# Feed-forward: one ScalarE eviction over three adjacent PSUM banks, second bias and residual addition on GpSimd

### What is the reference?

```python
q_mul = lambda x: _float_quantize(x, 5, 2)      # 8-bit float
q_acc = lambda x: _float_quantize(x, 5, 10)     # 16-bit float
def _qlinear(x, W, b):
    y = q_acc(jnp.einsum('bsk,nk->bsn', q_mul(x), q_mul(W)))
    return q_acc(y + q_mul(b))
h = jax.nn.relu(_qlinear(x, W1, b1))            # 96 -> 384
y = _qlinear(h, W2, b2)                         # 384 -> 96
...
t = t + _L2_ffn_ref(_ln_t(t), ...)              # layer 2, then attention
...
t = t + _L3_ffn_ref(_ln_t(t), ...)              # layer 3, the output
```

### What does the change do?

The three `ff1` banks of a chunk are placed side by side, banks 0 to 2 for even and 3 to 5 for odd chunks; `ff2` is in bank 6 in layer 2, and in banks 6 and 7 by turns in layer 3. One ScalarE instruction copies all three banks. VectorE waits for that one copy before the first of its three bias instructions. The second bias and the residual addition go to GpSimd, behind its rounding of the following chunk.

```diff
+class Placed(Banks):
+    def __init__(self, pairs):
+        used = [0] * BANKS
+        self.at = {}
+        for key, bank in pairs:
+            self.at[key] = (bank, used[bank])
+            used[bank] += 1
...
 def ffn_products(norm_follows):
-    keys = [("ff1", c, i) for c in range(2) for i in range(NFT)]
+    def first(c):
+        return [(("ff1", c), NFT * (c % 2))]
+    pairs = first(0) + first(1)
     for c in range(NCH):
         if c + 2 < NCH:
-            keys += [("ff1", c + 2, i) for i in range(NFT)]
-        keys += [("ff2", c)]
+            pairs += first(c + 2)
+        pairs += [(("ff2", c), 2 * NFT if norm_follows else 2 * NFT + c % 2)]
     if norm_follows:
-        keys += [key for stage, c in NORM_AFTER if stage != "last" for key in norm_keys(stage, c)]
+        keys = [key for stage, c in NORM_AFTER if stage != "last" for key in norm_keys(stage, c)]
+        pairs += [(key, i % (2 * NFT)) for i, key in enumerate(keys)] + [("gram", 2 * NFT + 1)]
...
+        def wide(c):
+            first = banks[("ff1", c)][0]
+            return s.psum[:, first:first + NFT, 0:CH]
...
             @block.gpsimd
             def _(pool):
-                for c in range(NCH):
-                    pool.wait_ge(act1_ready, NFT * c + on_pool.stop)
-                    if c >= 2:
-                        full(pool, ("ff2", c - 2))
-                    nc.gpsimd.tensor_copy(hq[c % 2][:, on_pool, :], act1[c % 2][:, on_pool, :],
-                                          saturate=False).then_inc(hq_pool, 1)
+                for c in range(NCH + 1):
+                    if c < NCH:
+                        pool.wait_ge(act1_ready, NFT * c + on_pool.stop)
+                        if c >= 2:
+                            full(pool, ("ff2", c - 2))
+                        nc.gpsimd.tensor_copy(hq[c % 2][:, on_pool, :], act1[c % 2][:, on_pool, :],
+                                              saturate=False).then_inc(hq_pool, 1)
+                    if c:
+                        d = c - 1
+                        moved(pool, ("ff2", d))
+                        if d >= 2:
+                            pool.wait_ge(added, d - 1)
+                        nc.gpsimd.tensor_scalar(out2[d % 2][:, :], sum2[d % 2][:, :], b2[:, 0:1], None,
+                                                ALU.add).then_inc(out2_ready, 1)
+                        pool.wait_ge(out2_ready, d + 1)
+                        at = slice(d * CH, (d + 1) * CH)
+                        nc.gpsimd.tensor_tensor(x[:, at], x[:, at], out2[d % 2][:, :], ALU.add).then_inc(added, 1)
...
                 def round1(c):
-                    for i in range(NFT):
-                        full(act, ("ff1", c, i))
-                        if c >= 2:
-                            act.wait_ge(act1_ready, NFT * (c - 2) + i + 1)
-                        nc.scalar.activation(sum1[c % 2][:, i, :], ps(("ff1", c, i))[:, 0:CH],
-                                             ACT.Copy).then_inc(emptied(("ff1", c, i)), 1)
+                    full(act, ("ff1", c))
+                    if c >= 2:
+                        act.wait_ge(act1_ready, NFT * (c - 1))
+                    nc.scalar.activation(sum1[c % 2][:, :, :], wide(c), ACT.Copy).then_inc(emptied(("ff1", c)), 1)
...
                 def bias1(c):
+                    moved(dve, ("ff1", c))
                     for i in range(NFT):
-                        moved(dve, ("ff1", c, i))
...
                     if c + 1 < NCH:
                         bias1(c + 1)
-                    if c:
-                        d = c - 1
-                        moved(dve, ("ff2", d))
-                        if d >= 2:
-                            dve.wait_ge(added, d - 1)
-                        nc.vector.tensor_scalar(out2[d % 2][:, :], sum2[d % 2][:, :], b2[:, 0:1], None,
-                                                ALU.add).then_inc(out2_ready, 1)
-                        dve.wait_ge(out2_ready, d + 1)
-                        at = slice(d * CH, (d + 1) * CH)
-                        nc.vector.tensor_tensor(x[:, at], x[:, at], out2[d % 2][:, :], ALU.add).then_inc(added, 1)
```

More of the change, by code:

```diff
@@ L103, in __getitem__ @@
         return self.at[key]
+class Placed(Banks):
[5 more added lines that the diff above has]
+            used[bank] += 1
+        assert len(self.at) == len(pairs)
 class Shared:
@@ L1682, in ffn_products @@
 def ffn_products(norm_follows):
-    keys = [("ff1", c, i) for c in range(2) for i in range(NFT)]
+    def first(c):
+        return [(("ff1", c), NFT * (c % 2))]
+    pairs = first(0) + first(1)
     for c in range(NCH):
         if c + 2 < NCH:
-            keys += [("ff1", c + 2, i) for i in range(NFT)]
-        keys += [("ff2", c)]
+            pairs += first(c + 2)
+        pairs += [(("ff2", c), 2 * NFT if norm_follows else 2 * NFT + c % 2)]
     if norm_follows:
-        keys += [key for stage, c in NORM_AFTER if stage != "last" for key in norm_keys(stage, c)]
-    return keys
+        keys = [key for stage, c in NORM_AFTER if stage != "last" for key in norm_keys(stage, c)]
+        pairs += [(key, i % (2 * NFT)) for i, key in enumerate(keys)] + [("gram", 2 * NFT + 1)]
+    return pairs
 def ffn(nc, s, layer, x_out=None):
@@ L1697, in ffn @@
     x = s.x_cols if norm_follows else s.x
-    banks = Banks(ffn_products(norm_follows), alone=("gram",) if norm_follows else ())
+    banks = Placed(ffn_products(norm_follows))
     take, full, moved, ps, filled, emptied = make_waits(s, banks)
@@ L1730, in _ @@
             def _(pool):
-                for c in range(NCH):
-                    pool.wait_ge(act1_ready, NFT * c + on_pool.stop)
-                    if c >= 2:
-                        full(pool, ("ff2", c - 2))
-                    nc.gpsimd.tensor_copy(hq[c % 2][:, on_pool, :], act1[c % 2][:, on_pool, :],
-                                          saturate=False).then_inc(hq_pool, 1)
+                for c in range(NCH + 1):
[15 more added lines that the diff above has]
+                        nc.gpsimd.tensor_tensor(x[:, at], x[:, at], out2[d % 2][:, :], ALU.add).then_inc(added, 1)
+                pool.wait_ge(added, NCH)
                 pool.wait_ge(hq_pool, NCH)
@@ L1741, in ff1 @@
                 def ff1(c):
+                    take(pe, ("ff1", c))
                     for i in range(NFT):
[L1743 to L1746, removed]
+                        last = nc.tensor.matmul(wide(c)[:, i, :], w1[:, 128 * i:128 * (i + 1)],
+                                                xq[:, c * CH:(c + 1) * CH], start=True, stop=True)
+                    last.then_inc(filled(("ff1", c)), 1)
                 for c in range(2):
```

### Where does the old version spend its time?

How to read it: one execution, slowest core, us unless ns; L and a number is a source line. 1 busy time by engine, 2 the same in 40 slices (tenths; PEclk the granted TensorE clock), 3 DMA queues, 4 the chain that set the end, 5 groups by cost and what they waited for, 6 DMA issues and landing times. The chain is left out here.

```text
span 584.2 us, 7567 instructions; the slowest of 8 cores (573.9 to 584.2 us)
## 1 busy us (share of the span) xinstructions
PE 493.9 (85%) x2737; PEld 365.7 (63%) x2737; DVE 303.6 (52%) x802; ACT 191.0 (33%) x417; POOL 52.6 (9%) x43
## 2 busy tenths in 40 slices
PE   3999989999999775989994869988998995677964
PEld 1697877687986341487972457758997763264521
DVE  3798799646734525323140844403410454873756
ACT  4313002212021112441130643312240137872685
POOL 6202140000000000630000030000000000200011
PEclk9999989999999886966698859999997996866566
DMA  8600004330734421599107002467956720000002
GB/s 250 220 1 1 0 1 116 99 104 4 210 106 130 136 53 47 151 297 337 49 7 159 2 0 108 163 185 169 261 203 141 137 55 1 1 2 0 2 0 83
DMA packets 36168, 58.31 MB, mean 100 GB/s; under 512 B 2196, under 2 KB 31044, under 8 KB 35204
## 3 DMA queue, kind: packets, MB, share of 16 engines
q1 hardware_dynamic: 28196, 47.51, 28.4%
q10 hardware_dynamic: 7936, 10.32, 6.8%
HBM read 35.57 MB, written 22.25 MB: 99 GB/s over the span
## 5 line engine op out<-in xcount | busy, mean ns | idle before, releaser
L497 PE MATMUL psum<-stream_high,wconv_high 128*98 128x392 f32 (+1 forms) x248 | 81.2, 327 | 0.0
L497 PE MATMUL psum<-stream_low,wconv_high 128*98 128x392 f32 (+1 forms) x248 | 80.1, 323 | 0.0
L497 PE MATMUL psum<-stream_high,wconv_low 128*98 128x392 f32 (+1 forms) x248 | 80.0, 323 | 0.0
L145 PE MATMUL psum<-small_consts 128*128 128x320 f32 x122 | 40.3, 484 | 10.0 <-DMA small_consts<-small_in 10.0
L1344 ACT ACTIVATE xt<-psum,shift,rstd 112x96 f32<-112x96 f32 x112 | 39.2, 435 | 21.1 <-DVE shift L1371 21.0
L538 PE MATMUL psum<-band,vt 112*32 112x336 f32 (+6 forms) x312 | 40.5, 647 | 6.5 <-DMA band<-image 6.5
L497 PEld LDWEIGHTS psum<-stream_high,wconv_high 128*98 128x98 f32 x248 | 41.6, 168 | 5.8 <-issue 2.1
L497 PEld LDWEIGHTS psum<-stream_high,wconv_low 128*98 128x98 f32 x248 | 41.5, 167 | 4.0
L497 PEld LDWEIGHTS psum<-stream_low,wconv_high 128*98 128x98 f32 x248 | 41.7, 168 | 3.8
L145 PEld LDWEIGHTS psum<-small_consts 128*128 128x128 f32 x122 | 25.0, 212 | 21.3 <-DMA small_consts<-small_in 10.0
L538 PEld LDWEIGHTS psum<-band,vt 112*32 112x32 f32 x312 | 21.9, 132 | 24.6 <-issue 21.1
(11 more groups left out here) (254 smaller groups left out, 885.5 us busy)
## 6 DMA issues: line engine op xcount, KB each, us to landing
band<-image SPq DMA_DIRECT2D x30, 224.0 KB, 3.8
image<-prob SPq DMA_DIRECT2D x12, 392.0 KB, 4.3
turn<-rowf SPq DMA_DIRECT2D x6, 768.0 KB, 3.4
turn<-rowf ACTq DMA_DIRECT2D x6, 768.0 KB, 6.5
colin<-turn SPq DMA_DIRECT2D x12, 336.0 KB
colin<-turn ACTq DMA_DIRECT2D x12, 336.0 KB
m<-m_in SPq DMA_DIRECT2D x1, 3584.0 KB, 17.9
ma<-ma_in SPq DMA_DIRECT2D x1, 3584.0 KB, 27.5
```

The lines of the kernel that those rows point to most:

```text
L145: nc.tensor.matmul(out[:, 0:WARM_COLS], s.k["ident"][:, :], s.small_consts[:, 0:WARM_COLS], start=True, stop=True)
L497: last = nc.tensor.matmul(ps(key)[0:2 * TAPS, 0:2 * pairs * QV], wconv[w][:, first:first + 2 * TAPS], rows if pairs == QC else rows[:, :, ...
```

### What were the times without the change?

| | |
|---|---|
| time, median of 3 | 586.88 us (586.4 to 587.25) |
| profiled execution, its own time | 585.96 us |
| its span on the slowest core (core 1) | 584.2 us |
| spans of the eight cores | 573.9 to 584.2 us |
| granted TensorE clock of the eight cores | 0.866 to 0.879 |
| busy share: PE, DVE, ACT, POOL | 85%, 52%, 33%, 9% |
| first feed-forward, first product to last addition | 491.86 to 511.91 us |
| second feed-forward, first product to last addition | 561.06 to 581.03 us |

### Faster or slower?

Run time went up by 2.6%.

The changed kernel takes 601.42 us (median; 600.63 to 602.71) against 586.88: the ratio is 1.0263, with an interval of 1.0235 to 1.029. The profiled execution took 600.63 us and its slowest core, core 2, spans 598.8 us. Two medians of the experiments, 590.74 and 592.82 us, each contain one execution in which the cores of one die had a lower clock and took longer; without it they are 590.14 and 592.35 us, and the ratios leave it out.

The account below looks back on a forecast made before the run. VectorE and GpSimd mostly excluding each other bounds chunks: 2.24 to about 3.3 us over 14 chunks, 14 to 15 us, plus about 1.5, gives 602 us; 594 if only the residual ran freely, about 585.5 in the strongest not-slower case.

Parts of the forecast that it names:

- the pace: Both feed-forward stages: a chunk goes from 2.24 to about 3.3 us, over 14 chunks 14 to 15 us.
- The wide copy: ScalarE, each feed-forward chunk: one copy of 1344 columns takes about 1.25 to 1.3 us where three took 1.43.
- The wait for the whole copy: VectorE's first bias starts only behind the whole copy; ScalarE's loop becomes copy 1.3, biases 0.7, rounding 0.5: about 2.5 us.
- GpSimd's second bias: On GpSimd, each feed-forward chunk: the bias should take as much as its rounding, 0.56 us.
- the forecast's way to a kernel that is not slower: GpSimd adds fp16 much faster than fp32, VectorE isn't held up; ScalarE's 2.1 us per chunk sets the pace: about 585.5 us.
- The residual: On GpSimd, each feed-forward chunk: 1.13 us, by its additions of 392 columns in 1.02 us and 784 in 1.83.
- The two engines excluding each other: VectorE's four instructions (1.3 us) and GpSimd's three (2.3 us) per chunk mostly exclude each other: 3.3 to 3.7 us.
- The fixed extra: Both stages: later first bias and longer end (bias and residual 1.7 us where they took 0.95) add about 1.5 us.

### Why the forecast came true, and where its steps did not

The kernel became 14.5 us slower, 601.42 us against 586.88, because GpSimd's own list of instructions per chunk of 448 columns is longer than a chunk took before. In the changed kernel it is rounding 0.60, second bias 1.61 and residual 1.03 us without a pause, 3.25 us per chunk where VectorE and ScalarE needed 2.24. Moving only the bias and the residual to GpSimd, with the three separate copies kept, took 598.42 us against 585.84 (a ratio of 1.020). The wide copy alone took 590.14 (1.007). So GpSimd's work is the main cause, and the wide copy a lesser one.

**The direction and the size:** right. The forecast was 602 us with 3.3 us per chunk; measured were 601.42 and 3.25. Its terms, 14 to 15 us for the pace and 1.5 fixed, give 602.4 to 603.4 on the median of 586.88; 602 comes out at their low end, or on the 585.96 of the profiled execution. The close agreement is luck: the terms below missed in both directions.

**The wide copy, put at 1.25 to 1.3 us:** right, 1.27. The 0.9 ns a column of an earlier copy alone gives 1.2 us for its 1344 columns. The size agrees with the Trainium skill, page "ScalarE: Activation LUTs", section "What ACT_TABLE_LOAD costs": 186 ns plus 0.833 ns a column, from which one estimates 1.31 us; the trace's 1.27 decides.

**The wait for the whole copy, put at a chunk of 2.5 us:** right in kind. With the wide copy alone a chunk took 2.40 us, ScalarE waiting 0.22 us for two biases that could no longer run beside the copy. Merging saved 0.16 us of ScalarE's time and lost more in overlap.

**GpSimd's second bias, put at 0.56 us because the rounding takes that:** this is the step that failed most clearly. It took 1.40 us beside an idle VectorE and 1.61 beside a busy one. With a plain copy of the same tile in its place that instruction took 0.56 us and the kernel 594.3 us against 585.84. With a constant for the bias column it still took 1.32 to 1.54 us; written as an addition of two tiles it took 0.93 to 0.95, little less than the residual's 1.03 with its fp32 input; so the forecast's way to a kernel that is not slower, fp16 additions much faster than fp32 ones, was not there either. The size of an elementwise step on GpSimd was taken from another operation of the same width, and the operation was what mattered.

**The residual, put at 1.13 us:** 1.03. Its 448 columns of fp32 and fp16 took about what 392 columns of two fp32 inputs took elsewhere in the kernel (1.02 us); whether the type or something else makes the difference is not shown. The Trainium skill, page "GPSIMD Engine Reference", section "Elementwise — side-by-side cycle accounting", has about 2.6 cycles per element for two inputs. By that at 1.2 GHz one estimates 0.97 us plus the instruction's start, and 1.03 agrees.

**The two engines excluding each other, put at 3.3 to 3.7 us per chunk:** true as an effect, but not what set the pace. VectorE's first bias went from 328 to 623 ns in the median. GpSimd itself lost only 0.21 us on the bias and 0.05 on the rounding, about 0.25 of the 1.0 us that a chunk grew. The rest is its own work. The forecast added GpSimd's 0.56 + 0.56 + 1.13 and VectorE's 1.3 us, about 3.6 if they never overlap, and took 3.3 because some would. That this comes so near the real list of 0.60 + 1.61 + 1.03 is chance: a bias put about 1 us too low on GpSimd was made up by VectorE's time, which was not in the pace. What would have told them apart is whether the time falls when a long GpSimd instruction is swapped for a short one: with the plain copy it fell by about half the loss (a ratio of 1.0128 against 1.0263), and the other half is what the wide copy, the exclusion and the longer ends of the stages still cost.

The exclusion does matter once the list is shorter. With the bias as an addition of two tiles that instruction is 0.66 us shorter, but a chunk only 0.22, 3.03 us on average. With the copy in place of the bias GpSimd had 2.3 us of work per chunk and ScalarE's loop, as with the wide copy alone, 2.4, yet chunks took 2.69 us on average, VectorE's rounding lasting 1.19 us instead of 0.38 in every second one. The Trainium skill, page "SBUF — State Buffer", section "Who interferes with whom", states that VectorE's two-port modes contend with GpSimd for a shared pair of ports: whichever instruction issues first has the pair for its whole length, and the other "fully blocks". The trace agrees with such a wait: the rounding of 1.19 us starts 0.09 us after a GpSimd addition and ends 0.25 us after it, so it waited out the addition. How much of the 2.69 is exclusion and how much the order of the three engines' lists was not separated.

**The fixed extra, put at 1.5 us for both stages:** too small, and hidden by other errors. In each stage the first chunk's residual starts 2.4 us later than before, counted from the first product: 1.1 us because its sum is ready later behind the wide copies, 1.3 because from there to the residual, the bias and its signals, it is 1.7 us instead of 0.4. The last residual is 0.4 us longer. That makes 5.7 us in both stages. The six distances between the seven additions grew by 6.2 us in the first stage and 6.3 in the second, 12.5 in all, less than the 14 to 15 us that 14 chunks were forecast to cost. And 1.9 us came back, which was not foreseen: the norm behind the first feed-forward begins on VectorE while GpSimd still finishes the residuals. The rest of the way to the spans' difference of 14.6 us is the stretch before the first feed-forward, which the change does not touch: it was 1.5 us shorter on the profiled core than on the one profiled before.

### What carries over to other kernels?

Moving work to an idle engine is worth what that engine takes for the same operation on the same data; a rounding of the same width on GpSimd told nothing of the price of a TENSOR_SCALAR (0.56 against 1.40 us). Add up the receiving engine's whole list per iteration and set it against the pace of now, and only then ask what the giving engine wins. And merging three evictions into one saves little (0.16 us here) where the consumer could have begun after the first.

### What did the runs show of the hardware?

- On GpSimd, for 96x448 fp16: plain copy 0.56 us, addition of two tiles 0.93, TENSOR_SCALAR with a constant 1.32, with a column operand 1.40. VectorE took 0.33 us for the last.
- One ScalarE instruction over three adjacent PSUM banks, 128x1344, took 1.27 us; three instructions took 1.43 together.
- GpSimd's addition held VectorE's instructions until it ended: a rounding of 0.38 us took 1.19, and a step on 112x4 values 1.01 us instead of 0.16.
- TensorE, with the same products in a stage of 29.1 us instead of 20.1, was granted 0.50 of its clock (1.2 GHz) throughout on the profiled core, where before it had 0.75 in the mean, part of the time at 1.00 (2.4 GHz) and part at 0.50.
